# Expert results scattered tile by tile to the order of tokens and fetched densely; semaphores cleared beside work; gate bias on VectorE

## The chip, the cores and the metric

The kernel runs on one core of one Trainium2 chip. A core has five engines with an instruction stream each: TensorE (PE, matmuls; its weight loads are listed as PEld), VectorE (DVE), ScalarE (ACT), GpSimd (POOL) and SyncE (SP), which here issues nearly all DMAs. POOL issues the indirect DMAs, whose addresses come from a table in SBUF. The metric is the device time of one execution in microseconds. "Granted clock" is the share of full speed that TensorE's throttle allowed; its two levels are 1.2 and 2.4 GHz.

## The reference

A decoder with two layers over 16 batches of 112 tokens of 256 values. Layer 0 is a kernel attention, a cross attention by clusters and a gated feed-forward network; layer 1 is a trigonometric self-attention, a cross attention and a mixture of 16 experts with two chosen for each token, beside a shared expert. Each sub-layer ends with a residual and a layer norm. The change lies around the last sub-layer:

```python
logits = xf @ gate_w + gate_b
scores = softmax(logits, axis=-1)
top_vals, top_idx = top_k(scores, 2)
cw = (one_hot(top_idx, 16) * top_vals[..., None]).sum(axis=1)
h = einsum('td,edh->teh', xf, w1) + b1
g = einsum('td,edh->teh', xf, w3) + b3
y = einsum('teh,ehd,te->td', silu(h) * g, w2, cw) + cw @ b2
z = silu(xf @ sw1 + sb1) * (xf @ sw3 + sb3) @ sw2 + sb2
x = layernorm(x + y + z)
```

## The kernel before

The program is a row of blocks (`nc.Block()`). In a block each engine has its own stream of instructions, written out by hand and joined by semaphores; at the end of a block all engines meet at a barrier. So the order of the work is the order in the source, for each engine.

The blocks are: constants; the kernel and cluster attention (opening phase); the feed-forward network with both attentions of layer 1 (middle phase), at whose end the last norm and the gate's logits are made for each group of four batches; the routing with the shared expert; the expert tiles; and the combine with the last norm. The opening and middle phases draw their semaphores from one scope, the three last blocks from a second. When a scope ends, a block of its own lets POOL clear all its semaphores one by one (`semaphores`, L70 to L80), 124 for the first scope and 60 for the second.

Gate logits (`gate_logits`, L1177): for each batch two matmuls over the halves of the 256 features, and a third with one row, which adds the bias as ones times `gate_b`. ACT copies the logits of a group into `raw`.

Routing (`phase_routing_and_shared_expert`): DVE turns `raw` into chances, the two best experts, the shares `chosen`, and for each choice a `slot`: the row at which the token stands when all choices are sorted by expert, each expert's part filled up to whole tiles of 128 rows. TILES is 43. POOL then scatters the tokens to `sorted_x` in memory by 32 indirect DMAs (16 batches times 2 choices, L2041). Beside this, PE, ACT and DVE run the shared expert, and SP loads the weights of the 16 experts.

Expert tiles (`phase_expert_tiles`): SP loads a tile of `sorted_x` (four buffers) and the biases of its expert; PE transposes and projects; ACT and DVE apply bias, silu and product; PE projects back; DVE copies the result to `ys` (three buffers, `keep_y`), and SP stores it to `sorted_y`:

```python
def store(j):
    sp.wait_ge(y_kept, j + 1)
    sp.dma_start(k.sorted_y[j * P:(j + 1) * P, :], ys[:, j % YL, :]).then_inc(stored[j % YL], 16)
```

Combine (`phase_combine_and_layernorm`): POOL gathers for each batch the two rows of each token from `sorted_y` by 32 indirect DMAs (L2445) into `found`. DVE adds them, times their shares, to `y` (which holds x and the shared expert), takes statistics, and normalises in groups of four batches; ACT only takes the root. SP stores each group.

## Time and profile before

| What | Value |
|---|---|
| Three timed runs | 1774.87, 1784.6, 1784.92 us; median 1784.6 |
| Profiled execution | 1774.71 us, span 1772.9 us |
| PE busy | 1591.4 us (90%), 7720 instructions |
| DVE busy | 797.5 us (45%) |
| ACT busy | 704.1 us (40%) |
| POOL busy | 111.6 us (6%) |
| Mean granted clock | 0.950 |

A busy share is a mean over stages that have different limits. The time outside the span, 1.8 us, belongs to start and end of the execution. The blocks around the change, from the span's start: the middle phase ends at 1383 us, the routing runs from 1393 to 1527, the expert tiles from 1527 to 1718, the combine from 1719 to 1768.

### The profile page before, as it was taken

To read this page: it belongs to the slowest core of one execution; us is meant where nothing else is said; L and a number is where in the kernel's file an instruction comes from. 1 tells how busy PE (TensorE), PEld (TensorE's weight loads), DVE (VectorE), ACT (ScalarE), POOL (GpSimd) and SP (SyncE) were. 2 spreads that over 40 slices of the span, in tenths; PEclk is the share of its full clock that TensorE was granted. 3 is DMA by queue.
4 is the path that set the end of the run, shared out by engine and by line. 5 is a ranking of instruction groups with operands and counts; after the bars stand their busy time and mean duration, and the time that the engine had idled before them with its cause. 6 is when DMAs were issued, how large, how long until landed. Compare 5 with 4: busy or idle time off the path is not lost. (4 is left out here: it accounts for less than half of the span.)

```text
span 1772.9 us, 22066 instructions
## 1 busy us (share of the span) xinstructions
PE 1591.4 (90%) x7720; PEld 965.3 (54%) x7720; DVE 797.5 (45%) x1831; ACT 704.1 (40%) x1385; POOL 111.6 (6%) x166
## 2 busy tenths in 40 slices
PE   6687699999999999998889999999988799899960
PEld 5565445565565555555455545555555455577750
DVE  3666734156339238345634334433334332244436
ACT  1444430137436534733744455545543111133320
POOL 1000000000100100100010000000000051000015
PEclk9998789999999999999989999999998799999985
DMA  9422202400000000010000000002000561354523
GB/s 279 159 70 70 70 19 90 163 0 1 1 1 0 1 0 1 11 56 9 27 10 10 10 18 9 18 10 59 1 1 1 186 223 42 117 153 145 154 81 108
DMA packets 57273, 105.61 MB, mean 60 GB/s; under 512 B 6027, under 2 KB 36190, under 8 KB 57167
## 3 DMA queue, kind: packets, MB, share of 16 engines
q1 hardware_dynamic: 54094, 96.87, 16.9%
q0 software_dynamic: 3072, 7.34, 1.4%
q8 instruction: 65, 1.06, 0.3%
q14 instruction: 42, 0.34, 0.1%
HBM read 87.28 MB, written 16.91 MB: 59 GB/s over the span
## 5 line engine op out<-in xcount | busy, mean ns | idle before, releaser
L988 PE MATMUL c_ring<-arena 128*128 128x448 f32 x1024 | 391.8, 541 | 3.4 <-DVE arena L1549 3.4
L988 PEld LDWEIGHTS c_ring<-arena 128*128 128x128 f32 x1024 | 192.1, 190 | 186.5 <-issue 178.6
L1811 DVE TENSOR_REDUCE arena<-d_sc_ps 112x2 f32<-112x974 f32 x64 | 75.0, 1172 | 199.8 <-PE d_sc_ps L1132 199.8
L1094 PE MATMUL c_ring<-arena 128*122 128x512 f32 x256 | 122.6, 606 | 5.0 <-ACT arena L1395 5.0
L1308 ACT ACTIVATE arena<-c_ring,ffn_scale 128x448 f32<-128x448 f32 x64 | 40.2, 633 | 205.1 <-PE c_ring L988 205.0
L1078 PE MATMUL c_ring<-arena 128*128 128x487 f32 x256 | 118.6, 592 | 1.6 <-ACT arena L1372 1.6
L974 PE MATMUL c_ring<-x_feat,arena 128*128 128x448 f32 x256 | 100.8, 553 | 0.7 <-PEq L365 0.7
L1442 ACT ACTIVATE arena<-d_sc_ps,arena 112x487 f32<-112x487 f32 x128 | 84.5, 670 | 3.5 <-DVE arena L1811 3.4
L1144 PEld LDWEIGHTS d_sc_ps<-ident,arena 112*122 112x122 f32 x512 | 52.5, 145 | 48.9 <-issue 48.9
L1132 PE MATMUL d_sc_ps<-arena 64*112 64x487 f32 x256 | 72.3, 643 | 7.0 <-ACT arena L1442 6.4
L974 PEld LDWEIGHTS c_ring<-x_feat,arena 128*128 128x128 f32 x256 | 49.5, 195 | 48.4 <-issue 47.1
L1430 ACT COPY arena<-d_sc_ps 122x448 f32<-122x448 f32 x64 | 34.0, 532 | 102.8 <-PE d_sc_ps L1144 102.8
L1163 PEld LDWEIGHTS d_m_ps<-arena 122*64 122x64 f32 x1024 | 50.8, 139 | 42.3 <-DVE arena L1819 21.8
L1163 PE MATMUL d_m_ps<-arena 122*64 122x112 f32 x1024 | 64.7, 270 | 9.3 <-DVE arena L1819 9.3
L951 POOL TENSOR_SCALAR_AFFINE_SELECT d_work<-d_work 112x448 f32<-112x448 f32 x64 | 34.9, 581 | 574.9 <-ACT d_work L1336 574.9
L1395 ACT COPY arena<-c_ring 122x512 f32<-122x512 f32 x64 | 37.4, 584 | 78.0 <-PE c_ring L1094 78.0
L1094 PEld LDWEIGHTS c_ring<-arena 128*122 128x122 f32 x256 | 44.3, 187 | 43.7 <-issue 34.7
L1078 PEld LDWEIGHTS c_ring<-arena 128*128 128x128 f32 x256 | 45.1, 194 | 39.9 <-issue 34.7
L1144 PE MATMUL d_sc_ps<-ident,arena 112*122 112x112 f32 x512 | 66.7, 276 | 0.0
L2347 PE MATMUL t_y_ps<-arena,t_aT 128*128 (+1 forms) x258 | 63.0, 380 | 1.4 <-ACT t_aT L2382 1.4
L1381 ACT COPY arena<-c_ring 128x487 f32<-128x487 f32 x64 | 36.3, 567 | 60.1 <-PE c_ring L1078 60.1
L2328 PE MATMUL t_gate_ps<-arena,t_xT 128*128 x172 | 59.3, 468 | 0.4 <-issue 0.4
(325 smaller groups left out, 2573.6 us busy)
## 6 DMA issues: line engine op xcount, KB each, us to landing
t_b<-in_ffn_b SPq DMA_DIRECT2D x43, 352.0 KB, 3.6
arena<-in_ffn_w SPq DMA_DIRECT2D x18, 704.0 KB, 8.3
arena<-in_ctx_tok SPq DMA_DIRECT2D x32, 375.0 KB
arena<-in_ctx_feat SPq DMA_DIRECT2D x16, 375.0 KB, 3.0
d_qk<-in_ctx_tok SPq DMA_DIRECT2D x16, 375.0 KB
sorted_x<-d_qk SPq DMA_DIRECT2D x11, 512.0 KB, 6.6
t_x<-sorted_x SPq DMA_DIRECT2D x43, 128.0 KB, 2.9
sorted_y<-t_ys SPq DMA_DIRECT2D x43, 128.0 KB, 2.9
```

The lines of the kernel that those rows point to most:

```text
L974: mm = nc.tensor.matmul(ring[:, at, 0:GN], weight[:, c, o * P:(o + 1) * P], k.x_feat[:, c, g * GN:(g + 1) * GN], start=(c == 0), stop=(c = ...
L988: mm = nc.tensor.matmul(ring[:, at, 0:GN], weight[:, c, o * P:(o + 1) * P], src[:, c, :], start=(c == 0), stop=(c == HC - 1))
L1078: mm = nc.tensor.matmul(ring[:, at, 0:NJ], wkv[:, c, m * P:(m + 1) * P], kvin[:, lane, c, 0:NJ], start=(c == 0), stop=(c == C - 1))
L1094: mm = nc.tensor.matmul(ring[0:JT, at, :], kvin[:, lane, c, j * JT:(j + 1) * JT], wkv[:, c, INNER:2 * INNER], start=(c == 0), stop=(c == C ...
L1132: mm = nc.tensor.matmul(sim_ps[0:T, half, 0:NJ], qT[rows, lane, p, :], kT[rows, lane, p, :], start=True, stop=True)
L1144: mm = nc.tensor.transpose(eT_ps[0:JT, half, j * T:(j + 1) * T], ex[:, half, j * JT:(j + 1) * JT], k.ident[0:T, 0:T])
L1163: mm = nc.tensor.matmul(o_ps[CW * half:CW * half + CW, p * T:(p + 1) * T], v[:, lane, j, h * CW:(h + 1) * CW], xT[:, half, j, :], start=(j ...
L1308: nc.scalar.activation((hb, ha)[layer][:, o, :], ring[:, u % FFN_RING, 0:GN], ACT.Gelu, scale=k.ffn_scale[:, 2 + layer, o:o + 1]).then_inc ...
L1442: nc.scalar.activation(ex[:, half, 0:NJ], sim_ps[0:T, half, 0:NJ], ACT.Exp, bias=mx[:, lane, h:h + 1], accum_out=rs[:, lane, 0, h:h + 1]). ...
L1811: nc.vector.tensor_reduce(mx[:, lane, 2 * p:2 * p + 2], sim_ps[0:T, :, 0:NJ], AX.X, ALU.max, negate=True).then_inc(e_maxed, 1)
L2328: mm = nc.tensor.matmul(ps[:, j % 2, 0:INTER], xT[:, j % 2, c, :], w13[:, bass.ds(e, 1), 2 * which + c, :].rearrange("p a n -> p (a n)"), ...
L2347: mm = nc.tensor.matmul(y_ps[:, j % 2, 0:D], aT[0:n, j % 2, o, :], w2[0:n, bass.ds(e, 1), o, :].rearrange("p a n -> p (a n)"), start=(o == ...
```

## The change

Four things are done. The results of the experts are no longer stored in sorted order and gathered at the end: a table `home` in memory is filled in the routing with the number of the token's row for each slot (32 more indirect DMAs of single words), each tile loads its column of the table beside x, and POOL scatters the tile's rows to `by_token` by it. After the last tile SP fetches `by_token` densely, 16 DMAs of two batches each, issued inside the block of the tiles. In the combine, ACT scales the first share and normalises, POOL adds the first share to `y`, DVE does the rest. The semaphores of the opening phase are cleared by POOL at the start of the middle phase, those of the middle phase at the start of the expert tiles; the block of clears between them is gone. The bias of the gate is loaded to all 112 partitions and added by DVE at the head of the routing. The order of names is that of the diff:

```diff
+    def borrowed(self, stack, keep=False):
+        before = self.scope, self.in_scope
+        self.scope, self.in_scope = stack, []
+        yield self.in_scope
+        self.scope, self.in_scope = before
+        if not keep:
+            stack.close()
...
+        nowhere = k.sb(s, "c_nowhere", [TILES, P], U32)
...
+                sp.wait_ge(nowhere_made, 1)
+                sp.dma_start(k.home.rearrange("(j p) a -> j (p a)", p=P), nowhere[:, :]).then_inc(home_filled, 16)
...
+                nc.gpsimd.iota(nowhere[:, :], pattern=[[1, P]], base=TOP * NB * T, channel_multiplier=P).then_inc(nowhere_made, 1)
+                for one in k.over:
+                    pool.sem_clear(one)
...
-                            nc.tensor.matmul(out, k.x_feat[:, c, b * T:(b + 1) * T], gate_w[:, c, :], start=(c == 0), stop=False)
-                        mm = nc.tensor.matmul(out, k.ones[0:1, 0:T], gate_b[:, :], start=False, stop=True)
+                            mm = nc.tensor.matmul(out, k.x_feat[:, c, b * T:(b + 1) * T], gate_w[:, c, :], start=(c == 0), stop=(c == C - 1))
...
+                nc.gpsimd.iota(token[:, :, :], pattern=[[NB * T, TOP], [T, NB]], base=0, channel_multiplier=1).then_inc(numbered, 1)
...
+                pool.wait_ge(numbered, 1)
+                for b in range(NB):
+                    for n in range(TOP):
+                        pool.indirect_dma_start(out=k.home, out_offset=bass.IndirectOffsetOnAxis(ap=slot[:, n, b:b + 1], axis=0),
+                                                in_=token[:, n, b:b + 1], in_offset=None).then_inc(housed, 16)
...
+                    nc.vector.tensor_tensor(raw, raw, k.gate_b[:, :, :].to_broadcast([T, NB, E]), ALU.add).then_inc(gate_biased, 1)
+                    dve.wait_ge(gate_biased, 1)
...
+                    sp.dma_start(home[:, j:j + 1], k.home[j * P:(j + 1) * P, :]).then_inc(x_loaded[j % XL], 16)
...
-                def store(j):
-                    sp.wait_ge(y_kept, j + 1)
-                    sp.dma_start(k.sorted_y[j * P:(j + 1) * P, :], ys[:, j % YL, :]).then_inc(stored[j % YL], 16)
-                for i in range(TILES + 7):
+                for i in range(TILES + 2):
                     if i < TILES:
                         load(i)
                     if 0 <= i - 2 < TILES:
                         load_biases(i - 2)
-                    if 0 <= i - 7 < TILES:
-                        store(i - 7)
                 for n in range(YL):
                     sp.wait_ge(stored[n], len(range(n, TILES, YL)) * 16)
+                for b in range(0, NB, 2):
+                    for n in range(TOP):
+                        rows = k.by_token[(n * NB + b) * T:(n * NB + b + 2) * T].rearrange("(b t) d -> t b d", t=T)
+                        sp.dma_start(k.found[:, b:b + 2, n, :], rows).then_inc(k.fetched[b // 2], 16)
+            @block.gpsimd
+            def _(pool):
+                for one in k.finished:
+                    pool.sem_clear(one)
+                for j in range(TILES):
+                    pool.wait_ge(x_loaded[j % XL], (j // XL + 1) * 32)
+                    pool.wait_ge(y_kept, j + 1)
+                    pool.indirect_dma_start(out=k.by_token, out_offset=bass.IndirectOffsetOnAxis(ap=home[:, j:j + 1], axis=0),
+                                            in_=ys[:, j % YL, :], in_offset=None).then_inc(stored[j % YL], 16)
...
+                    pe.wait_ge(x_loaded[j % XL], (j // XL + 1) * 32)
...
             @block.gpsimd
             def _(pool):
                 for b in range(NB):
-                    for n in range(TOP):
-                        pool.indirect_dma_start(out=found[:, b, n, :], out_offset=None, in_=k.sorted_y,
-                                                in_offset=bass.IndirectOffsetOnAxis(ap=slot[:, n, b:b + 1], axis=0)).then_inc(gathered[b], 16)
-                for b in range(NB):
-                    pool.wait_ge(gathered[b], TOP * 16)
+                    pool.wait_ge(scaled, b + 1)
+                    nc.gpsimd.tensor_tensor(y[:, b, :], y[:, b, :], found[:, b, 0, :], ALU.add).then_inc(first_in, 1)
...
+                def normalise(g):
+                    act.wait_ge(shifted, g + 1)
+                    for i in range(GB):
+                        b = g * GB + i
+                        nc.scalar.activation(k.x_tok[:, b, :], k.x_tok[:, b, :], ACT.Identity, scale=tok[:, g % 2, 6, i:i + 1],
+                                             bias=tok[:, g % 2, 7, i:i + 1]).then_inc(normed, 1)
+                def scale_first(b):
+                    act.wait_ge(k.fetched[b // 2], TOP * 16)
+                    nc.scalar.mul(found[:, b, 0, :], found[:, b, 0, :], chosen[:, 0, b:b + 1]).then_inc(scaled, 1)
+                for b in range(GB):
+                    scale_first(b)
                 for g in range(G):
+                    if g < G - 1:
+                        for i in range(GB):
+                            scale_first((g + 1) * GB + i)
                     act.wait_ge(centred, (g + 1) * 7)
                     nc.scalar.activation(tok[:, g % 2, 5, :], tok[:, g % 2, 1, :], ACT.Sqrt).then_inc(rooted, 1)
+                    normalise(g)
             @block.vector
             def _(dve):
                 def weigh(b):
-                    dve.wait_ge(gathered[b], TOP * 16)
-                    nc.vector.scalar_tensor_tensor(out=k.x_tok[:, b, :], in0=found[:, b, 0, :], scalar=chosen[:, 0, b:b + 1],
+                    dve.wait_ge(k.fetched[b // 2], TOP * 16)
+                    dve.wait_ge(first_in, b + 1)
+                    nc.vector.scalar_tensor_tensor(out=k.x_tok[:, b, :], in0=found[:, b, 1, :], scalar=chosen[:, 1, b:b + 1],
                                                    in1=y[:, b, :], op0=ALU.mult, op1=ALU.add).then_inc(weighed, 1)
-                    dve.wait_ge(weighed, b * 2 + 1)
-                    nc.vector.scalar_tensor_tensor(out=k.x_tok[:, b, :], in0=found[:, b, 1, :], scalar=chosen[:, 1, b:b + 1],
-                                                   in1=k.x_tok[:, b, :], op0=ALU.mult, op1=ALU.add).then_inc(weighed, 1)
-                    dve.wait_ge(weighed, b * 2 + 2)
+                    dve.wait_ge(weighed, b + 1)
...
-                def normalise(g):
+                def invert(g):
                     dve.wait_ge(rooted, g + 1)
                     nc.vector.reciprocal(tok[:, g % 2, 6, :], tok[:, g % 2, 5, :]).then_inc(inverted, 1)
                     dve.wait_ge(inverted, g + 1)
-                    for i in range(GB):
-                        b = g * GB + i
-                        nc.vector.tensor_scalar(k.x_tok[:, b, :], k.x_tok[:, b, :], tok[:, g % 2, 0, i:i + 1], tok[:, g % 2, 6, i:i + 1],
-                                                ALU.subtract, ALU.mult).then_inc(normed, 1)
+                    nc.vector.scalar_tensor_tensor(out=tok[:, g % 2, 7, :], in0=tok[:, g % 2, 0, :], scalar=-1.0,
+                                                   in1=tok[:, g % 2, 6, :], op0=ALU.mult, op1=ALU.mult).then_inc(shifted, 1)
...
-        with k.semaphores():
-            phase_constants(k)
+        k.home = nc.dram_tensor("home", (TILES * P, 1), U32, kind="Internal").ap()
+        k.by_token = nc.dram_tensor("by_token", (TOP * NB * T + TILES * P, D), F32, kind="Internal").ap()
+        with k.semaphores(), ExitStack() as middle:
             place_ffn_weights(k, stack)
-            phase_kernel_and_cluster_attention(k)
-            phase_feed_forward_and_both_attentions(k)
-        with k.semaphores():
+            with k.borrowed(ExitStack()) as opening:
+                phase_constants(k)
+                phase_kernel_and_cluster_attention(k)
+                with k.borrowed(middle, keep=True) as k.finished:
+                    k.over = opening
+                    phase_feed_forward_and_both_attentions(k)
             phase_experts(k)
```

The order of instructions shows three places. POOL, from the routing to the end, before:

```order
L2041 DMA sorted_x<-x_tok,f_slot 5632x256 x32
L2008 UNCONDITIONAL_BRANCH
L2441 UNCONDITIONAL_BRANCH
L2445 DMA arena<-sorted_y,f_slot 112x256 x32
L2433 UNCONDITIONAL_BRANCH
L77 UNCONDITIONAL_BRANCH
L80 ISA x60
```

The same stretch of POOL in the changed kernel (a branch is the start or end of a block; ISA stands for semaphore clears):

```order
L2063 DMA sorted_x<-x_tok,f_slot 5632x256 x32
L2068 DMA home<-r_token,f_slot 5504x1 x32
L2029 UNCONDITIONAL_BRANCH
L2339 UNCONDITIONAL_BRANCH
L2342 ISA x69
L2346 DMA by_token<-t_ys,t_home 9088x256 x43
L2312 UNCONDITIONAL_BRANCH
L2480 UNCONDITIONAL_BRANCH
L2484 TENSOR_TENSOR f_y<-f_y,arena 112x256 x16
L2472 UNCONDITIONAL_BRANCH
L88 UNCONDITIONAL_BRANCH
L91 ISA x59
```

The 32 gathers have left the combine; 32 word scatters have come into the routing, 69 clears and 43 scatters into the tiles, 16 additions into the combine.

SP at the end of the expert tiles, before (the six last stores, then the combine's stores of the output):

```order
L2293 ISA
L2293 DMA t_b<-in_ffn_b 128x704
L2297 DMA sorted_y<-t_ys 128x256 x6
L2281 UNCONDITIONAL_BRANCH
L2434 UNCONDITIONAL_BRANCH
L2438 DMA out<-x_tok 112x1024 x4
L2433 UNCONDITIONAL_BRANCH
```

And in the changed kernel:

```order
L2325 ISA
L2325 DMA t_b<-in_ffn_b 128x704
L2337 DMA arena<-by_token 112x2x256 x16
L2312 UNCONDITIONAL_BRANCH
L2473 UNCONDITIONAL_BRANCH
L2477 DMA out<-x_tok 112x1024 x4
L2472 UNCONDITIONAL_BRANCH
```

The 16 fetches stand ahead of the branch that ends the block of the tiles, so ahead of its barrier.

PE at the end of the middle phase, before (the last of the group's four batches, then the first projections of the routing):

```order
L1184 MATMUL c_ring<-e_gate_w,x_feat 112x16 x2
L1185 MATMUL c_ring<-e_gate_b,ones 112x16
L912 UNCONDITIONAL_BRANCH
L2045 UNCONDITIONAL_BRANCH
L2072 MATMUL f_gate_ps<-x_feat,arena 128x448 x2
```

And in the changed kernel (from the transposes of the group's tokens on):

```order
L1192 MATMUL c_ring<-ident,x_tok 128x112 x8
L1203 MATMUL c_ring<-e_gate_w,x_feat 112x16 x8
L925 UNCONDITIONAL_BRANCH
L2073 UNCONDITIONAL_BRANCH
L2100 MATMUL f_gate_ps<-x_feat,arena 128x448 x2
```

The pair of rows L1184 and L1185 stands there four times before; the rows with `e_gate_b` are gone, here and in the three other groups.

## Rows read from the trace of the kernel before

**Rows 1.** Windows: us, busy PE, PEld, DVE, ACT, POOL, clock, DMA share, GB/s.

```profile
1377.00:1383.00 6.00, 5.40 (x24) 5.06 (x24) 0.00 (x0) 0.42 (x2) 0.00 (x0) 0.50 0.01 3
1717.00:1765.00 48.00, 0.00 (x0) 0.00 (x0) 31.79 (x96) 2.10 (x5) 30.04 (x32) 0.52 0.36 108
```

**Rows 2.** Instructions of two lines: duration in ns (min/median/max), first and last start.

```profile
L2445 POOL DMA_INDIRECT arena<-sorted_y,f_slot x32: 929/934/1024, 1719.4 to 1758.0; - x32
...
L2297 SPq DMA_DIRECT2D sorted_y<-t_ys x43: 319/320/811, 1543.1 to 1716.6; - x43
```

**Rows 3.** Timeline of DVE and ACT at the end: start, duration, idle before and its releaser.

```profile
1716.15 0.42 DVE L2414 COPY t_ys<-t_y_ps 128x256 f32<-128x256 f32 x1 [2.18 <-PE t_y_ps L2347]
...
1761.12 0.48 DVE L2463 SCALAR_TENSOR_TENSOR x_tok<-arena,f_chosen,x_tok 112x256 f32<-112x256 f32 x1
1761.64 0.43 DVE L2466 BATCH_NORM_STATS2 stats<-x_tok 112x6 f32<-112x256 f32 x1
1762.10 0.17 DVE L166 TENSOR_TENSOR g_tok<-stats 112x4 f32<-112x4 f32 x1
...
1763.12 0.20 ACT L2454 ACTIVATE g_tok<-g_tok 112x4 f32<-112x4 f32 x1 [9.64 <-DVE g_tok L177]
...
1763.90 1.05 DVE L2478 TENSOR_SCALAR x_tok<-x_tok,g_tok 112x256 f32<-112x256 f32 x3
```

**Rows 4.** Semaphore instructions by line: clears, barriers of two blocks, POOL's drain.

```profile
L80 POOLq EVENT_SEMAPHORE_RANGE_CLEAR  x184: 44/44/48, 1383.2 to 1772.6; - x184
...
L912 SPq EVENT_SEMAPHORE  x1: 17/17/17, 1383.2 to 1383.2; - x1
...
L76 SPq EVENT_SEMAPHORE  x2: 17/17/17, 1392.5 to 1772.9; - x2
...
L2008 POOLq DRAIN  x1: 2662/2662/2662, 1471.5 to 1471.5; - x1
```

**Rows 5.** Timeline of SP's issues at the end of the routing.

```profile
1526.12 0.47 SPq L1960 DMA_DIRECT2D arena<-in_ffn_w  x1
1526.97 1.29 SPq L2287 DMA_DIRECT2D t_x<-sorted_x  x3
```

**Rows 6.** Timeline around the gate logits, second to fourth group.

```profile
1308.67 1.17 DVE L1811 TENSOR_REDUCE arena<-d_sc_ps 112x2 f32<-112x974 f32 x1 [6.00 <-PE d_sc_ps L1132]
...
1369.62 0.36 PE L1185 MATMUL c_ring<-e_gate_b,ones 1*112 1x16 f32 x2
...
1369.91 0.56 PE L1184 MATMUL c_ring<-e_gate_w,x_feat 128*112 128x16 f32 x4
...
1378.19 0.55 PE L1185 MATMUL c_ring<-e_gate_b,ones 1*112 1x16 f32 x2
...
1378.67 0.93 PE L1184 MATMUL c_ring<-e_gate_w,x_feat 128*112 128x16 f32 x4
```

**Rows 7.** Timeline at the start of the routing.

```profile
1393.12 0.43 DVE L2138 TENSOR_TENSOR arena<-raw,arena 112x256 f32<-112x256 f32 x1
...
1393.92 0.42 ACT L2123 ACTIVATE arena<-arena 112x256 f32<-112x256 f32 x1
...
1399.33 0.68 DVE L2220 SCALAR_TENSOR_TENSOR f_aT<-f_up_ps,sb,f_gate 128x448 f32<-128x448 f32 x1 [3.79 <-ACT f_gate L2113]
```

**Rows 8.** Timeline of POOL, the last of its 32 scatters of x.

```profile
1468.48 0.94 POOL L2041 DMA_INDIRECT sorted_x<-x_tok,f_slot  x1 [0.30 <-issue]
```

**Rows 9.** DMA issues: median us from issue to landing.

```profile
sorted_x<-x_tok,f_slot POOLq DMA_INDIRECT x32, 2.6
```

**Rows 10.** Timeline of SP's issues, at the start and in the routing.

```profile
2.16 0.46 SPq L372 DMA_DIRECT2D wq<-in_L_attn_Wq  x1
2.68 0.46 SPq L372 DMA_DIRECT2D wk<-in_L_attn_Wk  x1
...
1398.64 1.83 SPq L1959 DMA_DIRECT2D arena<-in_ffn_w  x1
```

**Rows 11.** POOL's groups by form: count, busy us, mean ns, idle before.

```profile
L407 POOL TENSOR_TENSOR k2s<-k 128x224 f32<-128x224 f32 x8 | 5.3, 657 | 59.7 <-ACT k L572 59.7
```

More of the change, by code:

```diff
@@ L1939, in phase_experts @@
             phase_routing_and_shared_expert(k, y, chosen, slot, tile_expert, weights)
+            k.found = k.arena[0:T, 0:NB * TOP * D].rearrange("p (b a n) -> p b a n", b=NB, a=TOP)
+            k.fetched = [k.sem(f"g_fetched{n}") for n in range(NB // 2)]
             phase_expert_tiles(k, tile_expert, weights)
-        phase_combine_and_layernorm(k, y, chosen, slot)
+        phase_combine_and_layernorm(k, y, chosen)
 def load_experts(k, sp, weights, experts, loaded):
@@ L1988, in phase_routing_and_shared_expert @@
         slotf = spare[0:T, 1968:1968 + TOP * NB].rearrange("p (a b) -> p a b", a=TOP)
+        tile_no, tilef = (spare[0:1, at:at + TILES] for at in (2704, 2752))
         ended = spare[0:1, 2000:2000 + TILES * E].rearrange("p (j e) -> p j e", j=TILES)
@@ L2268, in phase_expert_tiles @@
         ys = k.sb(s, "t_ys", [P, YL, D])
+        home = k.sb(s, "t_home", [P, TILES], U32)
         xT_ps = k.ps(s, "t_xT_ps", [P, 512])
```

38 lines of the change are left out of this document (21 added, 17 removed).

## The prediction, made before the result

> **What bounds the kernel now.** I read the page first: TensorE (PE) is busy for nine tenths of the span (the table above), so a cut elsewhere counts only where PE stands still. The windows show where that is: in the last 48 us no matmul runs, while DVE and POOL are busy for 31.8 and 30.0 us [rows 1]. The instructions of the gather line tell why: 32 indirect DMAs of 0.934 us, from 1719.4 to 1758.0, one every 1.245 us, one after the other on POOL [rows 2]. The timeline shows DVE behind them; from the last copy out of PSUM (1716.15 + 0.42 = 1716.57) to the end of the last normalisation (1763.90 + 1.05 = 1764.95) pass 48.4 us [rows 3]. A second standstill lies in the middle: the barrier that ends the middle phase is passed at 1383.2, the next one at 1392.5, and between them only POOL works, on semaphore clears [rows 4]. The third place is less visible: the bias of the gate is 16 matmul groups with one row of weights, on PE itself.
>
> **Clears beside work.** Before, 124 of the 184 clears stand between two barriers: 1392.5 - 1383.2 = 9.3 us in which nothing else runs [rows 4], 75 ns for each clear. What a plain barrier costs stays, and is spent before 1383.2; elsewhere SP's last issue ends at 1526.59 and its next begins at 1526.97, 0.4 us [rows 5]. The whole **9.3 us** goes. Of the clears, 56 (4.2 us) move to POOL at the start of the middle phase, ahead of a ramp and two masks; POOL's own next work there, on the attention, waits for ACT for much longer than that. Another 69 (5.2 us) move to the start of the expert tiles, where the first result is there only 16 us after the start (SP's first load at 1526.97 [rows 5], the first of 43 stores at 1543.1 [rows 2]). Without that cover they would cost those 4.2 and 5.2 us. The end clears 59 in place of 60, which is nothing.
>
> **Gate bias.** 16 bias groups leave PE. At full clock one takes 1369.91 - 1369.62 = 0.29 us, in the last group of four batches 1378.67 - 1378.19 = 0.48 us [rows 6], because the granted clock is 0.50 there [rows 1], the lower of the two levels, 1.2 GHz. In the early groups PE goes straight on, and DVE's next reduction has waited 6.00 us for PE [rows 6], so they are on the path. In the third the copy of the logits stands ahead of the square root on ACT and waits for the bias; in the fourth PE's end is nearly the phase's end. 12 x 0.29 + 4 x 0.48 = **5.4 us** gained. The addition on DVE that replaces them is one operation of 0.43 us at the head of the routing; DVE then stands idle for 3.79 us before its first multiplication, waiting for ACT, which waits for PE [rows 7]. I put it at 0; without that cover it costs 0.5.
>
> **The home table.** 32 more indirect DMAs follow the 32 that scatter x. Those end at 1469.4 [rows 8], their pitch is 1.245 us, and a drain of 2.66 us follows their landing [rows 4]. The new ones end near 1469.7 + 39.8 = 1509.5, with landing (2.6 us [rows 9]) and drain near 1515, and the phase ends only after 1526.6, when SP has issued the last weights [rows 5]. They are hidden by nearly 12 us; behind them on POOL only the end of its block waits. At the start of the expert tiles the first transpose waits for x and for the home column, which SP issues one DMA later: 1.29 / 3 = 0.43 us [rows 5], **0.4 us** lost, once; later loads run three tiles ahead.
>
> **Scatter and fetch.** Each tile's result is scattered by POOL in place of a store by SP: one instruction of 1.25 us in a tile of (1716.6 - 1543.1) / 42 = 4.1 us [rows 2], landing after 2.6 us [rows 9], with three buffers. That hides, except for the last tile: 0.3 us to start [rows 8] and 2.6 us to land, 2.9 us after 1716.57. Then SP issues 16 dense fetches, two rows of 1 KB for each of 112 partitions. The closest rows are two weight loads of the same shape at the start of the kernel, at 2.16 and 2.68: 0.52 us each [rows 10], so 8.3 us. They are issued inside the block of the tiles, so all engines pass the barrier only after the last one, 0.4 us later; by then the first fetches have landed. Up to here: 2.9 + 8.3 + 0.4 = 11.6 us.
>
> **Combine.** ACT scales the first share, POOL adds it to y, DVE multiplies and adds the second share and takes the statistics, ACT normalises. ACT does 112x256 in 0.42 us [rows 7]; POOL's addition took 0.657 us for 224 columns [rows 11], by columns 0.75 us for 256. DVE needs 0.52 us from its product to the next instruction and 0.46 for the statistics, 0.98 a batch [rows 3]. The first product waits for ACT and POOL, with two hand-overs 1.3 us. The moments of a group take from 1762.10 to 1763.12, 1.0 us [rows 3], four times; inverse and shift about 0.4 us, three times in the stream. After the last group come the root, the inverse and four normalisations on ACT, 0.25 + 0.4 + 4 x 0.42 = 2.4 us. If all engines run side by side: 1.3 + 16 x 0.98 + 4.1 + 1.2 + 2.4 = 24.7 us, set by DVE.
>
> No row shows what POOL's addition and DVE's product cost when both stream whole operands out of SBUF. The nearest overlap is DVE's products beside POOL's indirect DMAs, which keep their 0.934 us [rows 2]. So the lower bound is 0 (no gain, since DVE's own work stays). The upper bound is that the two take turns: 0.75 + 0.52 = 1.27 us a batch in place of 0.98, 16 x 0.29 = 4.6 us, and half a microsecond in each group's moments, whose small operations have two operands too: 6.6 us, in all 31.3 us. I take the upper end, because here both read two full tiles at the same time, while an indirect DMA's instruction reads a column of indices. The Trainium skill (SBUF — State Buffer, Who interferes with whom) says that a DVE instruction with two SBUF inputs and a GpSimd instruction that reads SBUF contend, and that the second one blocks. No row here shows it yet; by it the combine would be the long one, without it the short one.
>
> The whole tail: 11.6 + 31.3 = 42.9 us in place of 48.4, a gain of **5.5 us** (12.1 with the short combine). What is late next is DVE with POOL, no longer a DMA.
>
> **Sum.** -9.3 - 5.4 + 0.4 - 5.5 = -19.8 us. The profiled execution took 1774.71 us with a span of 1772.9; 1774.7 - 19.8 = 1754.9 us. The timed runs lie at 1774.87, 1784.6 and 1784.92: with the profiled one, two at about 1775 and two at about 1785, and the profile doesn't tell why. I add half of that difference, 5 us: **1760 us**, against a median of 1784.6.
>
> **Rivals.**
> 1. POOL and DVE don't hinder each other: 6.6 us less, 1753 us. For it: the indirect DMAs beside DVE's products. Against it: they read little.
> 2. The fetches are held back by a full queue. Among the weights of the routing phase an issue takes 1.83 us once many are outstanding [rows 10]. 16 x (1.83 + 0.05) = 30 us in place of 8.3 puts the barrier 22 us later, and the gain is gone: 1782 us. For it: 16 fetches in a row. Against it: that stall came at the eleventh load of a stream of several times the bytes (4 MB were ahead of it, the fetches are 3.7 MB in all).
> 3. The saved pause isn't used: the routing phase starts 9.3 us earlier, but then waits for something that was ready only because of the pause, or stays at the lower clock for longer. Half of the pause and of the bias returns: 1760 + 7 = 1767 us. Against it: its first weights were loaded in the middle phase.
> 4. Slower: the home table. Its 32 DMAs write 112 single words each, far apart in memory. If one takes longer than 1.245 + 12 / 32 = 1.6 us, POOL's block ends after SP's and PE waits; 20 us are lost again at 1.6 + 20 / 32 = 2.2 us, and at 3 us 32 x 1.4 = 45 us, 25 above before: 1805 us. For it: no row shows such small pieces written by index. Against it: POOL's 0.94 us is for the same count of rows. The Trainium skill (DMA: Bandwidth & Descriptors, Specifications) says that transfers below 512 B are done as read-modify-write, which speaks against this table; no row here prices it.
>
> **Chances.** Forecast 0.55, rival 1 0.28, rival 2 0.06, rival 3 0.07, rival 4 0.04. A measurement of this kernel tells about 1% (18 us) from no change. The forecast is 1.4% below the median and passes that bound in about 8 cases of 10, since the two groups of runs blur it; rival 1 nearly always, rival 3 in some, rival 2 not: faster 0.75, within 1% 0.21, slower 0.04. The range: below, rival 1 with the faster group of runs, 1748, less 3 for errors in the sum, 1745; above, the forecast with the slower group, 1765, and rival 3 with it, 1772.
>
> **What would show it.** The changed kernel's page should have no clears in the middle, and the first routing matmul within half a microsecond of the barrier. The bias matmuls should be gone from PE. POOL's home DMAs should end some 15 us before the routing phase does. From the last copy out of PSUM to the last normalisation: 43 us, with 16 issues on SP of 0.5 us, and DVE's products 1.3 us apart (1.0 if rival 1 holds). The prediction is wrong if a fetch takes over 1 us to issue, if the tile's pitch leaves 4.1 us, or if the routing stage grows.

## The result and the profile after

The changed kernel takes **1752.9 us** (median of 4 runs, 1748.4 to 1754.9) against 1779.7 us before (4 runs, 1773.6 to 1784.9): ratio 0.9845, 95% interval 0.9811 to 0.9878. It is faster by 1.55%; the forecast was 1760 us within 1745 to 1772. The profiled execution took 1748.39 us with a span of 1746.7, against 1774.71 and 1772.9.

I cut both spans at the same events, to see where the 26.2 us came from:

| stage, from the end of the one above to ... | before | after | difference | forecast |
|---|---|---|---|---|
| opening: SP's first issue of the middle phase | 234.6 | 231.5 | -3.1 | 0 |
| middle: end of ACT's last copy of gate logits | 1148.4 | 1142.4 | -6.1 | -5.4 |
| pause: first matmul of the routing | 9.65 | 0.30 | -9.35 | -9.3 |
| routing: SP's first load of the tiles | 134.3 | 133.6 | -0.7 | 0 |
| tiles: end of the last copy out of PSUM | 189.6 | 190.9 | +1.3 | +0.4 |
| tail: end of the last normalisation | 48.4 | 39.75 | -8.6 | -5.5 |
| rest: end of the span | 7.95 | 8.25 | +0.3 | 0 |

First the middle. These are the changed kernel's timeline around the barrier, and its instructions by line (durations in ns, minimum / median / maximum, then first and last start):

```profile
1370.52 3.14 PE L1203 MATMUL c_ring<-e_gate_w,x_feat 128*112 128x16 f32 x16 [0.71 <-ACT x_feat L1425]
1373.70 0.21 ACT L1431 COPY raw<-c_ring 112x64 f32<-112x64 f32 x1 [3.32 <-PE c_ring L1203]
...
1374.21 0.42 DVE L2164 TENSOR_TENSOR raw<-raw,gate_b 112x256 f32<-112x256 f32 x1 [5.31 <-PEq L925]
1374.21 3.33 PE L2100 MATMUL f_gate_ps<-x_feat,arena 128*128 128x448 f32 x4 [0.56 <-PEq L925]
...
1380.13 0.68 DVE L2250 SCALAR_TENSOR_TENSOR f_aT<-f_up_ps,sb,f_gate 128x448 f32<-128x448 f32 x1 [2.94 <-ACT f_gate L2141]
```

```profile
L2068 POOL DMA_INDIRECT home<-r_token,f_slot x32: 937/942/944, 1450.5 to 1489.1; - x32
...
DMA to landing us min/median/max: 4.5/5.7/11.3
...
L2029 POOLq COMPARE_BRANCH  x1: 33/33/33, 1500.5 to 1500.5; - x1
L2029 POOLq DRAIN  x1: 5287/5287/5287, 1500.6 to 1500.6; - x1
...
L2029 SPq EVENT_SEMAPHORE  x1: 17/17/17, 1507.7 to 1507.7; - x1
```

The pause is gone: 0.3 us after the last logits are copied the routing's first matmul starts, where 124 clears had stood [rows 4]. The bias's addition takes 0.42 us on DVE, which still waits 2.94 us for ACT before its first multiplication (3.79 before [rows 7]), so it costs nothing. But the home table is hidden only just: POOL waits for its landings until 1500.5, drains for 5.3 us, and is done at 1505.9, 1.8 us ahead of the barrier; I had expected 12.

Then the tail, in the timeline of all engines:

```profile
1698.28 0.42 DVE L2454 COPY t_ys<-t_y_ps 128x256 f32<-128x256 f32 x1 [2.18 <-PE t_y_ps L2387]
1699.46 0.96 POOL L2346 DMA_INDIRECT by_token<-t_ys,t_home  x1 [1.64 <-DVE t_ys L2454]
1701.87 7.93 SPq L2337 DMA_DIRECT2D arena<-by_token  x16
1710.22 3.30 ACT L2497 ACTIVATE arena<-arena,f_chosen 112x256 f32<-112x256 f32 x8 [13.68 <-PEq L2312]
1710.81 6.23 POOL L2484 TENSOR_TENSOR f_y<-f_y,arena 112x256 f32<-112x256 f32 x8 [10.39 <-ACT arena L2497]
1711.64 0.86 DVE L2514 SCALAR_TENSOR_TENSOR x_tok<-arena,f_chosen,f_y 112x256 f32<-112x256 f32 x1 [12.94 <-POOL f_y L2484]
1712.54 0.43 DVE L2517 BATCH_NORM_STATS2 stats<-x_tok 112x6 f32<-112x256 f32 x1
1712.88 0.49 DVE L2514 SCALAR_TENSOR_TENSOR x_tok<-arena,f_chosen,f_y 112x256 f32<-112x256 f32 x1
...
1721.26 2.77 POOL L2484 TENSOR_TENSOR f_y<-f_y,arena 112x256 f32<-112x256 f32 x4 [4.21 <-ACT arena L2497]
1721.27 0.73 DVE L178 TENSOR_TENSOR g_tok<-stats 112x4 f32<-112x4 f32 x1
1721.93 0.15 DVE L179 TENSOR_TENSOR g_tok<-stats 112x4 f32<-112x4 f32 x1
1722.00 0.69 DVE L180 TENSOR_TENSOR g_tok<-stats 112x4 f32<-112x4 f32 x1
1722.72 0.65 DVE L182 TENSOR_SCALAR g_tok<-g_tok 112x4 f32<-112x4 f32 x1
1723.29 0.15 DVE L183 SCALAR_TENSOR_TENSOR g_tok<-g_tok 112x4 f32<-112x4 f32 x1
1723.47 0.58 DVE L186 SCALAR_TENSOR_TENSOR g_tok<-g_tok 112x4 f32<-112x4 f32 x1
...
1734.72 0.16 DVE L178 TENSOR_TENSOR g_tok<-stats 112x4 f32<-112x4 f32 x1
...
1736.38 2.07 ACT L2492 ACTIVATE x_tok<-x_tok,g_tok 112x256 f32<-112x256 f32 x4 [0.44 <-DVE g_tok L2529]
```

From the copy's end (1698.70) to the first scaling (1710.22) pass 11.5 us: 3.2 until the first fetch, 7.9 for 16 issues, the rest the barrier. The combine from there to the end of the last normalisation (1738.45) takes 28.2 us. DVE's products are 0.86 us apart and not 1.27, although POOL adds beside them. It is the small operations of the moments that grow: 0.16 us each in the last group (1734.72), when POOL is done, but 0.58 to 0.73 for four of the six shown in the second (from 1721.27), when POOL adds.

### The profile page after: what moved, and what is told of

Its sections match the earlier page's. It is cut to its first block and busy times, and to the rows that moved or that the text cites. A ratio compares the mean times of both kernels' runs of the same rounds, so it can differ in the third digit from the quotient of the medians.

```text
span 1746.7 us, 22127 instructions
## 1 busy us (share of the span) xinstructions
PE 1583.9 (91%) x7688; PEld 958.2 (55%) x7688; DVE 789.0 (45%) x1804; ACT 718.8 (41%) x1417; POOL 165.2 (9%) x227
## 5 line engine op out<-in xcount | busy, mean ns | idle before, releaser
L970 POOL TENSOR_SCALAR_AFFINE_SELECT d_work<-d_work 112x448 f32<-112x448 f32 x64 | 34.9, 581 | 575.2 <-ACT d_work L1354 575.2
L1399 ACT COPY arena<-c_ring 128x487 f32<-128x487 f32 x64 | 36.3, 567 | 61.8 <-PE c_ring L1097 61.7
```

## Experiments

**The parts by themselves.** First the bias alone, in the kernel before:

```
-      nc.tensor.matmul(out, k.x_feat[...], gate_w[:, c, :], start=(c == 0), stop=False)
-  mm = nc.tensor.matmul(out, k.ones[0:1, 0:T], gate_b[:, :], start=False, stop=True)
+      mm = nc.tensor.matmul(out, k.x_feat[...], gate_w[:, c, :], start=(c == 0), stop=(c == C - 1))
...
+  nc.vector.tensor_tensor(raw, raw, k.gate_b[:, :, :].to_broadcast([T, NB, E]), ALU.add)
```

> The kernel before with one part of the change alone: the gate's bias leaves TensorE and is added by DVE at the head of the routing. Theory (the prediction's term): the 16 bias groups stood on the path, so the stretch from the barrier that ends the opening phase to the barrier that ends the middle phase shrinks by 5.4 us (from 1148.7 to 1143.3; in the changed kernel it was 1142.6), the clears between the phases still take 9.3 us, and the run is 5.4 us shorter, ratio 0.997. Rival: the 6.1 us that the changed kernel's middle phase lost are mostly chance, since a stretch at a granted clock of 0.93 (1174 to 1200 us) stood in the one profile and not in the other; then the middle phase shrinks by 1 to 2 us and the ratio is 0.999 or more.

Measured: 1769.2 us, ratio 0.9939 (0.992 to 0.9959), so 7 to 14 us and more than either theory. The middle phase took 1142.4 us. Two controls belong to it, the kernel before with only the room for the tile, and the kernel before once more:

```
+    k.gate_b = k.sb(stack, "gate_b", [T, 1, E])
```

> The kernel before with nothing but an unused tile of the size of the gate's bias in the on-chip memory, so that every later tile lies 64 bytes further, as in the changed kernel. The kernel with the bias alone ran 0.61% faster, 11 us, and its stages account for 6.1; its opening phase took 231.3 us in place of 234.6. Theory: the place of the tiles has no effect, the ratio is 1.000 within 0.002, and the opening varies from run to run. Rival: the shift of the tiles makes the opening phase 3 us shorter, ratio 0.998 or less, and that gain is a part of the changed kernel's.

> The kernel before once more, for the stages of a second execution. Theory: the opening phase varies by chance between about 231 and 238.5 us from one execution to the next, since the changed kernel and its variants show both, and the other stages agree with the first execution within 0.5 us, the tiles within 1.5. Rival: the opening is 234.5 us again and the middle phase 1148.5, so that the 3 us of the opening are a constant difference of the two kernels.

The room alone changes nothing: ratio 1.0006 (0.9993 to 1.0019). The opening took 238.9 us there and 230.3 in the second execution of the kernel before; all executions together show 230.3 to 231.6, 234.6, or 238.1 to 238.9, with and without the change. So the 3.1 us of the opening are chance. But the second execution's middle phase took 1152.0 us where I had expected 1148.5 within 0.5. The middle has at least two forms in both kernels. They differ in the granted clock long before the first gate logits, in the 40 us that begin 620 us after the opening's end:

| execution | clock 620 to 660 us after the opening | clock 945 to 960 us after it | middle, us |
|---|---|---|---|
| before; with the room only | 1.00 | 0.89 | 1148.45; 1148.50 |
| late fetches; one column; all three (below) | 1.00 | 1.00 | 1138.70; 1138.75; 1138.79 |
| before, again | 0.91 | 0.89 | 1152.04 |
| bias alone; changed kernel | 0.91 | 1.00 | 1142.36; 1142.40 |

Two executions of versions tried further below stand outside this table: with the scalings ahead the middle took 1141.33 us, with the addition on TensorE 1137.35, each over 1 us less than its form. Their clock differs from that of all the others in the 20 us that begin 780 us after the opening (0.83 in place of 0.91), ahead of the first gate logits; why they are shorter is open.

Like compared with like, the bias is worth 9.7 us in both forms; of the 6.1 us seen in the two first profiles, 3.6 had been hidden by the form. The timelines of TensorE in the first gate group show why it is more than 5.4, first the kernel before, then the bias alone:

```profile
1178.83 0.47 PE L1184 MATMUL c_ring<-e_gate_w,x_feat 128*112 128x16 f32 x4
...
1181.89 1.07 PE L1132 MATMUL d_sc_ps<-arena 64*112 64x487 f32 x4
1182.90 1.75 PE L1144 MATMUL d_sc_ps<-ident,arena 112*122 112x112 f32 x8
```

```profile
1179.16 1.65 PE L1184 MATMUL c_ring<-e_gate_w,x_feat 128*112 128x16 f32 x16
1180.75 1.07 PE L1132 MATMUL d_sc_ps<-arena 64*112 64x487 f32 x4
1181.75 0.98 PE L1144 MATMUL d_sc_ps<-ident,arena 112*122 112x112 f32 x8
```

A group of four batches takes 3.06 us with the bias (1178.83 to 1181.89) and 1.59 without, so a bias costs 0.37 us and not 0.29: with nothing between them, the gate's own matmuls follow one another faster too. And behind the group the same eight matmuls of 112 columns take 1.75 us in place of 0.98. The windows of both stretches (columns as in [rows 1]) show the granted clock:

```profile
1179.60:1194.60 15.00, 15.00 (x90) 9.47 (x90) 5.42 (x9) 6.02 (x16) 0.00 (x0) 0.89 0.05 21
```

```profile
1176.30:1191.30 15.00, 15.00 (x102) 8.78 (x100) 5.57 (x10) 7.84 (x21) 0.00 (x0) 1.00 0.09 27
```

The clock fell to its lower level for part of this stretch in each of the three executions with the bias matmuls and in none of the eleven without them. By estimate that is 15 x 0.11 = 1.6 us, and the 40 us that begin 7 us behind the second group (0.87 in place of 0.91) are another 1.6. With three groups of 1.47 us and the last one, 5.40 us before and 3.14 after at the lower level, the sum is 4.4 + 2.3 + 3.2 = 9.9 us, close to 9.7. That the bias matmuls bring the fall about is shown by taking them away alone; by what in them the chip decides is open.

Next the clears, put back into the changed kernel in a block between the phases:

```
-        with k.semaphores(), ExitStack() as middle:
...
+        k.over = k.finished = []
+        with k.semaphores():
+            ...
+            phase_feed_forward_and_both_attentions(k)
+        with k.semaphores():
+            phase_experts(k)
```

> The changed kernel with the clears put back between the phases, 124 or so in a block of their own, and none beside work. Theory: the pause comes back whole, 9.3 us from barrier to barrier, and nothing else moves, so about 9 us over the changed kernel: 1762 us, ratio 0.990. Rival (the third of the prediction): part of the pause is given back elsewhere, because the clears beside work cost something at the start of the middle phase or of the tiles, or the routing starts at a lower clock without the pause; then the routing, tile or middle stage is shorter by 3 us or more than in the changed kernel and the run lies at 1756 to 1759 us, ratio 0.987 to 0.9885.

Measured: 1759.5 us, ratio 0.9901 (0.9873 to 0.9929). The pause is 9.79 us; the middle (1142.35), the routing (133.9) and the tiles (191.2) are each within 0.4 us of the changed kernel. The clears beside work cost nothing and the whole pause was gain; rival 3 of the prediction is out. Of the lower clock that it feared the runs show the opposite: TensorE's second group of projections in the routing took 2.72 us in the kernel before, 2.34 with the clears put back and 1.99 without the pause, and the granted clock of the first 6 us was 0.55 before and 0.67 after. That is the 0.7 us by which the routing is shorter.

**The home table.** Without its 32 scatters, and with eight more of them:

```
-  nc.gpsimd.iota(nowhere[:, :], pattern=[[1, P]], base=TOP * NB * T, channel_multiplier=P)...
+  nc.gpsimd.iota(nowhere[:, :], pattern=[[1, P]], base=0, channel_multiplier=P)...
...
-  for b in range(NB):
-      for n in range(TOP):
-          pool.indirect_dma_start(out=k.home, out_offset=..., in_=token[:, n, b:b + 1], in_offset=None).then_inc(housed, 16)
```

> The changed kernel without the 32 scatters that fill the home table; the table holds each row's own number instead, so results land in rows that are not their tokens'. Theory (the prediction's term of 0): the scatters are hidden, the routing stage from barrier to barrier stays at 133.6 us (within 0.5), and so does the run, ratio 0.9845; POOL's drain is as short as before, 2.7 us in place of 5.3, and its block ends 40 us or more ahead of the routing's end. Rival: the small writes hold up the loads of the experts' weights or the last matmuls, and the routing stage is shorter by 1 us or more without them.

```
+  for b in range(NB // 4):
+      for n in range(TOP):
+          pool.indirect_dma_start(out=k.home_again, out_offset=..., in_=token[:, n, b:b + 1], in_offset=None).then_inc(housed, 16)
```

> The changed kernel with eight more scatters of the same kind behind the 32 that fill the home table, into a table that nobody reads. Theory of the prediction: there are 12 us between the last landing with its drain and the end of the routing, eight more take 8 x 1.245 = 10 us and cost nothing. Theory after the changed kernel's profile: a word scatter is served in 1.46 us and not in 1.245 (landing grows from 4.5 to 11.3 us over the 32), and with a drain of 5.3 us POOL came to the barrier only 0.6 to 1.7 us ahead of SP; then the routing stage grows by 8 x 1.46 + 0.7 - 1.7 = about 10.5 us, to 144 us, and the run to 1763 us, ratio 0.9905.

Without them the routing takes 133.56 us against 133.58, and the profiled span is 1746.7 us in both: they are hidden. (The ratio, 0.9871 with 0.9838 to 0.9904, doesn't differ from the changed kernel's.) With eight more the routing takes 139.3 us, 5.7 longer; both theories missed, by 5.7 us and by nearly 5. (Here too the ratio, 0.987 with 0.9835 to 0.9904, doesn't differ clearly from the changed kernel's; the stage does.) POOL's instructions by line, first without, then with eight more:

```profile
L2029 POOLq DRAIN  x1: 2673/2673/2673, 1453.9 to 1453.9; - x1
```

```profile
L2029 POOLq DRAIN  x1: 5940/5940/5940, 1513.9 to 1513.9; - x1
L2029 SPq DRAIN  x1: 122/122/122, 1514.0 to 1514.0; - x1
L2029 SPq EVENT_SEMAPHORE  x1: 17/17/17, 1520.0 to 1520.0; - x1
```

Now POOL's drain ends 5.7 us after SP's, at 1519.8, and all engines wait for it. The scatters were not served in 1.46 us each, as I had read out of their landings: counted from the routing's start, the last landing came 6.7 us later and not 11.7. Why the very last one took 11.3 us to land, where the median was 5.7, is open. SP's load of the next expert's weights, issued 0.3 us behind it at 1489.40, is not enough to explain it: with eight more it follows the 32nd scatter just as closely (1495.90), and there none of the 32 took longer than 7.9 us, none of the eight longer than 9.3. What took away the cover that I had counted on is that latency and the drain: 2.66 us after 32 indirect DMAs, 5.29 after 64, 5.94 after 72.

**The combine.** POOL's addition cut to one column, and replaced by fills that read nothing:

```
-  nc.gpsimd.tensor_tensor(y[:, b, :], y[:, b, :], found[:, b, 0, :], ALU.add).then_inc(first_in, 1)
+  nc.gpsimd.tensor_tensor(y[:, b, 0:1], y[:, b, 0:1], found[:, b, 0, 0:1], ALU.add).then_inc(first_in, 1)
```

> The changed kernel with POOL's addition in the combine cut from 256 columns to one; the hand-overs stay, the first share of 255 columns is left out of the result. Theory (POOL's addition is what stretches DVE's small operations): the moments of the groups take 1.0 us each in place of 1.95, 3.0 and 3.0, the first product 0.48 in place of 0.86, the first addition about 0.5 less; the combine from its barrier to the last normalisation takes 28.3 - 5.0 - 0.4 - 0.5 = 22.4 us. Rival: the stretch comes from ACT or from the semaphores; the moments stay at 2 to 3 us and the combine at 27.5 us or more.

```
-  nc.gpsimd.tensor_tensor(y[:, b, :], y[:, b, :], found[:, b, 0, :], ALU.add).then_inc(first_in, 1)
+  nc.gpsimd.memset(found[:, b, 0, :], 0.0)
+  nc.gpsimd.memset(y[:, b, :], 0.0).then_inc(first_in, 1)
```

> The changed kernel with POOL's addition replaced by two fills with zeros of the same size, which read nothing (0.6 us a batch in place of 0.7); both shares of y are left out of the result. Theory: only POOL's reading hinders DVE, so the moments take 1.0 us each as with one column, and the combine 22.5 to 23 us. Rival: POOL's writing hinders as well; the moments of the first three groups take 2 to 3 us and the combine stays near 28 us.

The combine took 22.35 us with one column (22.4 expected) and 22.67 with the fills; the tails were 33.8 and 34.4 us, the ratios 0.9806 and 0.9817. DVE's groups by form (count, busy us, mean ns) in the changed kernel, with one column, and with the fills:

```profile
L182 DVE TENSOR_SCALAR g_tok<-g_tok 112x4 f32<-112x4 f32 x4 | 2.1, 514 | 0.1
L178 DVE TENSOR_TENSOR g_tok<-stats 112x4 f32<-112x4 f32 x4 | 1.8, 448 | 0.1
```

```profile
L178 DVE TENSOR_TENSOR g_tok<-stats 112x4 f32<-112x4 f32 x4 | 0.7, 180 | 0.1
L182 DVE TENSOR_SCALAR g_tok<-g_tok 112x4 f32<-112x4 f32 x4 | 0.7, 170 | 0.1
```

```profile
L189 DVE TENSOR_SCALAR g_tok<-g_tok 112x4 f32<-112x4 f32 x4 | 0.9, 218 | 0.1
L182 DVE TENSOR_SCALAR g_tok<-g_tok 112x4 f32<-112x4 f32 x4 | 0.7, 186 | 0.1
L178 DVE TENSOR_TENSOR g_tok<-stats 112x4 f32<-112x4 f32 x4 | 0.7, 166 | 0.1
```

So it is POOL's reading that stretches DVE's operations: 5.9 us of the combine, but for some 0.5 by which the first addition itself is shorter. Beside fills (in the second and third group; those of the first end before its moments) the operations with two operands keep their 0.17 us, and only the TENSOR_SCALARs grow a little. The Trainium skill (SBUF — State Buffer, Who interferes with whom) says just this: the second SBUF input of a DVE instruction contends with a GpSimd instruction that reads, and not with one that only writes, while a `tensor_scalar` can contend with both.

Next, ACT's scalings in another order, so that POOL's additions leave the moments:

```
-                for b in range(GB):
+                for b in range(3 * GB):
                     scale_first(b)
                 for g in range(G):
-                    if g < G - 1:
-                        for i in range(GB):
-                            scale_first((g + 1) * GB + i)
                     act.wait_ge(centred, (g + 1) * 7)
                     nc.scalar.activation(tok[:, g % 2, 5, :], tok[:, g % 2, 1, :], ACT.Sqrt).then_inc(rooted, 1)
+                    if g == 1:
+                        for i in range(GB):
+                            scale_first(3 * GB + i)
                     normalise(g)
```

> The changed kernel with ACT's scalings in another order, so that POOL's additions of the third and fourth group fall beside DVE's large products and no longer beside the moments. Theory: the large products are hardly slowed by POOL (0.86 us a batch with and without), only the small operations are, so the moments of the second and third group fall from 3.0 to about 1.0 us and the combine from 28.3 to 24.3 us; the run is 4 us shorter than the changed kernel, ratio 0.982. Rival: POOL and DVE take turns wherever they meet; then the additions lengthen the products by what the moments gain, and the combine stays at 27 to 28 us.

Measured: 1746.1 us, ratio 0.9827 (0.9809 to 0.9845). The combine took 26.6 us, between theory (24.3) and rival (27 to 28). DVE's timeline:

```profile
1717.61 1.02 DVE L2514 SCALAR_TENSOR_TENSOR x_tok<-arena,f_chosen,f_y 112x256 f32<-112x256 f32 x1
...
1721.96 0.17 DVE L178 TENSOR_TENSOR g_tok<-stats 112x4 f32<-112x4 f32 x1
...
1723.92 0.48 DVE L2529 SCALAR_TENSOR_TENSOR g_tok<-g_tok 112x4 f32<-112x4 f32 x1
1724.33 1.02 DVE L2514 SCALAR_TENSOR_TENSOR x_tok<-arena,f_chosen,f_y 112x256 f32<-112x256 f32 x1
```

The moments of the second and third group are short now (0.17 us an operation), which is worth 4 us. But two products take 1.02 us, a shift 0.48, and the first group's moments 2.8 in place of 1.9 (to the next product): more than half is given back. So the large products do have to take turns with POOL. In the steady run of the changed kernel DVE shows nothing of it (0.86 us a batch, as with one column), but POOL does: its additions take 0.72 us by themselves and 0.90 among the products.

```profile
L2484 POOL TENSOR_TENSOR f_y<-f_y,arena x16: 717/723/902, 1710.8 to 1730.0; 112x256 f32<-112x256 f32 x16
```

I read it so: the statistics (0.34 us from start to next start) read one operand, and POOL's turn lies mostly beside them; a product waits only where it meets an addition that has just begun. The lines fit this, but no run tests it by itself.

**The fetches.** Four issued in the tiles' block, twelve in the combine's:

```
-                for b in range(0, NB, 2):
-                    ...  # all 16 fetches
+                fetch(k, sp, range(0, 4, 2))
...
+                fetch(k, sp, range(4, NB, 2))
                 for g in range(G):
                     sp.wait_ge(normed, (g + 1) * GB)
```

> The changed kernel with only the first four fetches issued in the block of the tiles and twelve in that of the combine, so that the barrier does not wait for 16 issues. Theory: the barrier comes 6 us earlier, 5.5 us after the last copy out of PSUM in place of 11.5, the first scaling waits some 1 us for its data, and the combine then takes as long as before: 4.5 to 5.5 us off the tail, ratio 0.9815. Rival: the transfers set the pace (3.7 MB at the 290 GB/s of the fetches are 12.6 us), so the first batches are late and DVE's products slow down beside the writes; then only 1 to 2.5 us are gained.

Measured: 1746.1 us, ratio 0.9832 (0.9819 to 0.9845); the tail is 36.3 us, 3.5 less. The first scaling comes 4.6 us earlier, 6.95 us after the copy, but the combine then takes 1.1 us longer. ACT's timeline tells why:

```profile
1706.59 0.91 ACT L2502 ACTIVATE arena<-arena,f_chosen 112x256 f32<-112x256 f32 x2 [0.83 <-DMA arena<-by_token]
1708.34 0.91 ACT L2502 ACTIVATE arena<-arena,f_chosen 112x256 f32<-112x256 f32 x2 [0.84 <-DMA arena<-by_token]
```

A pair of batches lands every 1.75 us (2 x 224 KB: 262 GB/s), 0.87 us a batch, about what DVE needs. The transfers set the pace at first, as the rival said; they are even slower than its 290 GB/s, but more was gained (3.5 us) than its 1 to 2.5, as DVE needs hardly less time for a batch (0.86). Issuing still fewer fetches ahead of the barrier would not bring it forward: POOL's drain of 4.77 us, behind the last scatter, now ends at 1700.5, after SP's last issue, and the barrier comes at 1700.7.

**Versions meant to beat both kernels.** Late fetches, scalings ahead, and 40 of the last 59 clears in POOL's idle time in the combine; then the same with the addition on TensorE:

```
+                for one in k.served:
+                    pool.sem_clear(one)
```

> A version meant to beat the changed kernel: the late fetches, the scalings ahead, and 40 odd of the last 59 semaphore clears moved from the end of the program to POOL's idle time in the combine. Theory: the late fetches alone took 3.5 us off the tail and the scalings ahead 1.5 us; behind the late fetches POOL's additions come at the pace of the transfers, 1.75 us a pair, and the moments of the second and third group are free of them, so the tail is 33 to 34 us in place of 39.75; what follows the last normalisation shrinks from 8.2 to about 5.2 us; the run is 9 to 10 us shorter than the changed kernel, ratio 0.979. Rival: the two changes of the combine gain the same time, so that only the larger counts, 36 us of tail, and POOL's clears come too late to be hidden; ratio 0.982 or more.

```
-  nc.gpsimd.tensor_tensor(y[:, b, :], y[:, b, :], found[:, b, 0, :], ALU.add).then_inc(first_in, 1)
+  nc.tensor.matmul(both[b], k.ident[0:T, 0:T], y[:, b, :], start=True, stop=False)
+  nc.tensor.matmul(both[b], k.ident[0:T, 0:T], found[:, b, 0, :], start=False, stop=True).then_inc(first_in, 1)
```

> The same version with POOL's addition given to TensorE, which multiplies both parts by the unit matrix into PSUM; DVE's product then reads one operand from SBUF and one from PSUM, and POOL reads nothing. Theory: with nobody beside DVE's second operand the combine is as short as with POOL's addition cut to one column, 22.4 us and about 1 us for the pace of the transfers; the tail 30 to 31 us, the run 12 us shorter than the changed kernel, ratio 0.977. Rival: TensorE stands at the lower of its clock levels in the tail and takes 1.0 us or more a batch for its two multiplications, so that it sets the pace, or DVE reads PSUM more slowly; then the tail is 33 us or more, as with the addition on POOL.

Measured: 1742.4 us, ratio 0.980 (0.9779 to 0.982), and 1739.0 us, ratio 0.9793 (0.9776 to 0.981). The interval of the second lies below the changed kernel's (0.9811 to 0.9878), that of the first overlaps it a little; in the profiles, tail and rest together are 7.4 us (first) and 8.0 us (second) shorter than in the changed kernel. Between the two versions the runs don't decide. What follows the last normalisation shrank to 5.1 us in both, as expected. The tails were 35.5 us (33 to 34 expected) and 34.9 us (30 to 31 expected). Behind the late fetches the new order gains only 0.8 us. DVE's timeline in the first version shows one reason, a wait that the changed kernel doesn't have:

```profile
1720.84 0.18 DVE L2537 RECIPROCAL g_tok<-g_tok 112x4 f32<-112x4 f32 x1 [2.64 <-ACT g_tok L2513]
```

The first group's moments are done at 1717.33, but the root stands on ACT behind the scalings of the third group, and those now wait for their fetches (the last pair starts at 1718.38). So an order that was good with all data at hand costs 2.64 us with late data. In the second version the same wait takes 1.52 us, and TensorE's timeline speaks for its rival as well:

```profile
1703.54 1.06 PE L2501 MATMUL g_sum_ps<-f_y,ident 112*112 112x256 f32 x2
...
1705.25 1.06 PE L2501 MATMUL g_sum_ps<-f_y,ident 112*112 112x256 f32 x2
...
1709.24 0.59 PE L2501 MATMUL g_sum_ps<-f_y,ident 112*112 112x256 f32 x2
...
1710.11 0.59 PE L2501 MATMUL g_sum_ps<-f_y,ident 112*112 112x256 f32 x2
```

Up to 1708 us a batch takes 1.71 us there (the granted clock is 0.50), then 0.86, so the first four batches wait for TensorE. Multiplying y ahead, while TensorE idles, should mend half of that, by estimate from these durations, and the first root ahead of the third group's scalings the other wait; neither was tried.

## Why the prediction was right, point by point

The time lay within the range, 7 us below the forecast. What was to go did go: the pause, the bias on TensorE and the gathers. But two terms were mis-sized, both in the same direction (the bias by 4.3 us, the tail by 3.1), and in the combine POOL hinders other instructions than the forecast said. The measured 1752.9 us is the time of rival 1 (1753), and products 0.86 us apart look like its sign; that is chance, since POOL does hinder DVE.

- **Clears, -9.3.** Right: 9.35 us in the profile, 9.5 when undone. The work that I named covers the moved ones.
- **Gate bias, -5.4.** Mis-sized: 9.7 us. The step that failed is "12 x 0.29 + 4 x 0.48". It priced the bias matmuls alone; the gate's matmuls around them became faster too (0.37 us a batch in place of 0.29), and the clock's fall behind the first group, which is in the trace of before as a window of 0.89, went with them. The addition on DVE at 0 was right.
- **Home table, 0.** Right in its size, wrong in its margin: not "nearly 12 us" but 1.8. The step that failed is "with landing (2.6 us [rows 9]) and drain near 1515": single words land after 5.7 us, the last after 11.3, and the drain doubles with the number of DMAs. Rival 4's end (POOL's block ends after SP's) stood closer than its 0.04: with eight scatters more it was there. But the way to it was another, as the pitch stayed at 1.245 us (1450.5 to 1489.1).
- **Home column, +0.4.** Didn't come: the first transpose starts 2.77 us after SP's first load, 2.75 before. The tiles' +1.3 us is another matter: their second group of matmuls ran at the lower clock (2.55 us in place of 1.35). It does so in the kernel with the bias alone too (191.3 us), which has no home column. In the one with eight more scatters it does not (189.7 us), after a longer pause. Why the clock returns later is open.
- **Fetch, 11.6.** Right: 11.5, with 16 issues of 0.50 us. Rival 2, the full queue, didn't come.
- **Combine, 31.3 with turns, 24.7 without.** Between: 28.2. Rival 1 (no hindrance) is out, since taking POOL's reading away shortens it to 22.4. The step that failed is "0.75 + 0.52 = 1.27 us a batch": the turn is real, but the pitch is 0.86, by my reading because the statistics leave room for it. Even the 0.98 for DVE alone was too much: its 0.46 for the statistics is the time to the moments, which need them; to the next instruction it is 0.34, in the kernel before too. The Trainium skill's rule (SBUF — State Buffer, Who interferes with whom) held; the time that I drew from it, by adding up the turns, did not. The moments suffered more than the half microsecond that I gave them: 1.0 to 2.0 us a group.
- **Sum and +5 for two groups of runs.** The median of before's runs is where I put it (1779.7 us, 5 above the profiled one). The stages above show spread enough for it: an opening of about 231, 235 or 238.5 us and a middle of two forms 3.6 us apart. With the measured terms, -9.35 - 9.7 - 0.7 + 1.3 - 8.6 + 0.3 = -26.8 us, which is the difference of the medians, 1779.7 - 1752.9. That they agree so closely is luck: by the interval of the ratio the difference is 22 to 34 us.

## What to carry to other kernels

Before pricing a small edit from two profiles, take a second profile of the old kernel: here chance in two stages was worth up to 12 us, and hid 3.6 us of a 9.7 us gain until executions with the same clock pattern were compared. When two engines share a resource by turns, look for the instructions in the loop that don't need it: their time pays for the turns, and the short instructions between loops pay in full. Gains that were measured apart need not add: an order that helped with early data made DVE wait with late data. A cover is not safe because the issues fit under it; count the landing of the actual transfers and the drain behind them.

## What the runs showed of the hardware that I had not expected

- POOL's drain at the end of a block grows with the indirect DMAs that it issued there: 2.66 us after 32, 2.67 in another kernel after 32, 5.29 after 64, 5.94 after 72, so 0.083 us for each. In the tiles' block it took 4.77 us after 43, but began 1.2 us before the last scatter's instruction was through; the rest is again 0.083 us for each.
- Scatters of single words take 5.7 us to land, at the median, where rows of 1 KB take 2.6 [rows 9].
- A DVE operation on 4 columns, 0.16 us by itself, takes 0.58 to 0.73 us beside POOL's additions of 0.72: it ends with the addition. That the second to come is blocked until the first finishes is what the Trainium skill says (SBUF — State Buffer, Summary: rules for kernel authors); for these small operations the runs agree.
- The 16 bias groups, one row by 16 columns, 5.4 us by their own durations, cost 9.7 us, by estimate a third of it through the granted clock after them.
